# Delta-net decoder block: gate exponents from prefix sums broadcast by DMA instead of a TensorE product, and query products issued earlier

**Profiler page.** How to read it: one execution, slowest core, us unless ns; L and a number is a source line. 1 busy time by engine, 2 the same in 40 slices (tenths; PEclk the granted TensorE clock), 3 DMA queues, 4 the chain that set the end, 5 groups by cost and what they waited for, 6 DMA issues and landing times. The chain is left out here.

```text
span 3632.5 us, 64695 instructions
## 1 busy us (share of the span) xinstructions
PE 3452.5 (95%) x20328; PEld 2091.4 (58%) x20358; DVE 2213.2 (61%) x3984; ACT 1741.1 (48%) x4467; POOL 1674.0 (46%) x3100
## 2 busy tenths in 40 slices
PE   5899999999999999999999999999999999788997
PEld 4455566565666566665555555555666556555554
DVE  3555565555655566655555555555556555389987
ACT  2344444444444444444444444444444444366664
POOL 0455555555545455545455555555555555121221
PEclk9999999999999999999999999999999999899998
DMA  3211111112111111112111111121111111230000
GB/s 122 87 53 53 52 52 44 41 52 76 64 53 47 35 49 51 53 64 76 53 53 52 53 53 53 64 76 52 53 52 50 37 48 41 72 99 9 9 12 15
DMA packets 112329, 193.51 MB, mean 53 GB/s; under 512 B 54384, under 2 KB 54512, under 8 KB 101872
## 3 DMA queue, kind: packets, MB, share of 16 engines
q1 hardware_dynamic: 111984, 189.21, 15.4%
HBM read 172.39 MB, written 16.79 MB: 52 GB/s over the span
## 5 line engine op out<-in xcount | busy, mean ns | idle before, releaser
L502 PE MATMUL A<-xt,wqkv_sb 128*128 128x512 f32 x2048 | 995.8, 630 | 10.7 <-DMA cw<-in_convw 9.0
L1014 DVE SCALAR_TENSOR_TENSOR cv<-A,cw,cv 128x511 f32<-128x511 f32 (+2 forms) x768 | 573.8, 747 | 445.7 <-ACT cv L790 427.5
L502 PEld LDWEIGHTS A<-xt,wqkv_sb 128*128 128x128 f32 x2048 | 405.3, 203 | 444.7 <-issue 435.8
L1252 POOL TENSOR_TENSOR gle<-con,cur 128x512 f32<-128x512 f32 x128 | 135.1, 1077 | 1027.5 <-PE A L513 1027.5
L577 PE MATMUL A<-wout_sb,yT 128*128 128x512 f32 x1024 | 465.2, 597 | 11.1 <-ACT yT L858 11.1
L553 PE MATMUL A<-wz_sb,xt 128*128 128x512 f32 x1024 | 458.7, 596 | 13.4 <-DVE cv L1014 7.8
L1279 POOL TENSOR_TENSOR Xs<-Xs,Xd 128x126 f32<-128x126 f32 (+22 forms) x992 | 391.9, 395 | 77.8
L1276 POOL TENSOR_TENSOR Xd<-As,Xs 128x126 f32<-128x126 f32 (+22 forms) x992 | 383.7, 387 | 78.8 <-DVE As L1070 8.2
L804 ACT ACTIVATE th<-cv 128x512 f32<-128x512 f32 x256 | 161.3, 630 | 431.7 <-DVE cv L1014 431.7
L790 ACT ACTIVATE cv<-A,cw 128x512 f32<-128x512 f32 x256 | 175.4, 685 | 369.7 <-PE A L502 355.4
L553 PEld LDWEIGHTS A<-wz_sb,xt 128*128 128x128 f32 x1024 | 191.6, 191 | 249.4 <-issue 249.4
(11 more groups left out here) (183 smaller groups left out, 6383.3 us busy)
## 6 DMA issues: line engine op xcount, KB each, us to landing
wqkv_sb<-in_wqkv SPq DMA_DIRECT2D x64, 1024.0 KB, 6.5
wz_sb<-in_wz SPq DMA_DIRECT2D x32, 1024.0 KB, 7.1
wout_sb<-in_wout SPq DMA_DIRECT2D x32, 1024.0 KB, 6.1
wn<-in_wffn SPq DMA_DIRECT2D x32, 320.0 KB, 3.2
a_x<-in_x SPq DMA_DIRECT2D x4, 1024.0 KB, 5.2
xT_scratch<-xts SPq DMA_DIRECT2D x4, 1024.0 KB, 3.9
xt<-xT_scratch SPq DMA_DIRECT2D x4, 1024.0 KB, 4.9
b_xacc<-in_x SPq DMA_DIRECT2D x4, 1024.0 KB, 5.3
```

Source lines behind the costliest of these rows:

```text
L502: last = pe.matmul(slot(kind, m)[:, :], wqkv_sb[:, k, n * P:(n + 1) * P], xt[:, k, :], start=(k == 0), stop=(k == HC - 1))
L1014: ins = dve.scalar_tensor_tensor(o, slot(kind, m)[:, 0:T - j], cw[:, par, n, TAPS - 1 - j:TAPS - j], o, ALU.mult, ALU.add)
L1252: pool.tensor_tensor(gle[:, c % 2, :, :], le, per_head(cur[:, par, GLOG, c, :]), ALU.mult)\
```

**Starting point.**

- median of 3 runs: 3630.99 us (3623.95 to 3635.18)
- profiled execution, its own time: 3634.29 us
- its span in the profile: 3632.5 us
- mean granted TensorE clock: 0.965
- busy: PE, DVE, ACT, POOL: 3452.5, 2213.2, 1741.1, 1674.0 us
- busy in the 1000 us from 1000 to 2000: PE, DVE, ACT, POOL: 987.79, 593.16, 479.75, 507.03 us

**Task.**

```python
x = x + attn(layernorm(x)); x = x + cross(layernorm(x), ctx, ctx); x = x + ffn(layernorm(x))
# attn: qkv = silu(conv4(x @ W_qkv.T)); q, k to unit length per head
# y = o * silu(x @ W_z.T); y = y * rsqrt(mean(y * y) + 1e-6) * norm_w; out = y @ W_out.T
beta = jax.nn.sigmoid(b_raw)
g = -jnp.exp(A_log) * jax.nn.softplus(a_raw + dt_bias)
decay = jnp.exp(g)
def step(state, inp):
    q_t, k_t, v_t, b_t, d_t = inp
    state = state * d_t[..., None, None]
    Sk = jnp.einsum('bhi,bhij->bhj', k_t, state)
    delta = (v_t - Sk) * b_t[..., None]
    state = state + jnp.einsum('bhi,bhj->bhij', k_t, delta)
    o = jnp.einsum('bhi,bhij->bhj', q_t, state)
    return (state, o)
```

**Modification.** The exponents no longer come from a product for every pass. The first stage now makes, with four products for all passes, the running sums of the gates from the start of each block of 32 rows, one row for each chunk and head, and stores them in DRAM. Each pass loads them with four transfers that repeat a row over the 32 partitions of a block. VectorE takes the maximum of these rows and a per-partition sum within the block (`bounded`), and ScalarE takes the exponential of the difference, one instruction for each head with that sum as bias. GpSimd's masked gates and TensorE's `exponents` go. In the loop the query products move ahead of the merge of level 32, and the projections of the next pass' queries and the output products move forward into the places that became free; the order of VectorE and ScalarE follows.

```diff
@@ -48,7 +51,8 @@
 
     p, t = np.arange(P)[:, None], np.arange(P)[None, :]
     row, col = np.divmod(np.arange(BLK * HALF)[None, :], HALF)
-    tables = [p == t, p <= t, p > t, p >= 0 * t, row == 2 * col + p % 2]
+    tables = [p == t, p <= t, p >= 0 * t, row == 2 * col + p % 2, p > t, (p <= t) & (p // BLK == t // BLK)]
+    tables += [(p >= i * BLK) & (p <= t) for i in range(P // BLK)]
     return np.concatenate([np.asarray(a, np.float32) for a in tables], axis=1)
 
 
...
@@ -126,11 +134,16 @@
             for b in range(B):
                 sp.dma_start(xacc[:, b * NC:(b + 1) * NC, :], xv[b]).then_inc(s_x, 16)
                 sp.wait_ge(s_x, 16 * (b + 1))
+            sp.dma_start(tables[:, :], consts[:, CONST_COLS:CONST_COLS + GATE_COLS]).then_inc(s_con, 16)
             with sp.Fori(0, B) as b:
                 sp.wait_ge(s_xts, (b + 1) * NC + 1)
                 sp.dma_start(xT_dram[bass.ds(b, 1)].rearrange("a p n -> (a p) n"),
                              xts[:, :, :].rearrange("p a n -> p (a n)")).then_inc(s_store, 16)
-            sp.wait_ge(s_store, 16 * B + 1)
+            for b in range(B):
+                sp.wait_ge(s_ec, b + 1)
+                sp.dma_start(rows_dram[:, b * G:(b + 1) * G, :].rearrange("i n (m t) -> (n m) i t", t=P),
+                             since[:, b, :].rearrange("p (i t) -> p i t", t=P)).then_inc(s_store, 16)
+            sp.wait_ge(s_store, 2 * 16 * B + 1)
 
         @block.vector
         def _(dve):
...
@@ -209,9 +222,17 @@
                 last.then_inc(s_ab, 1)
 
             pe.wait_ge(s_gate, B + 1)
-            for i, m in enumerate((C_LE, C_ONE, C_GT)):
-                pe.matmul(ps_g[i][:, :], con[:, m * P:(m + 1) * P],
-                          gates(GLOG), start=True, stop=True).then_inc(s_cum, 1)
+            pe.wait_ge(s_con, 32)
+            flat_glog = glog[:, :, :].rearrange("p n m -> p (n m)")
+            for b in range(B):
+                if b >= 2:
+                    pe.wait_ge(s_ec, b - 1)
+                pe.matmul(ps_t[b % 2][:, :], flat_glog[:, b * P:(b + 1) * P], tables[:, G_ROWS * P:],
+                          start=True, stop=True).then_inc(s_cum, 1)
+            blocks, after = tables[:, G_BLK * P:(G_BLK + 1) * P], tables[:, G_GT * P:(G_GT + 1) * P]
+            upto, every = (con[:, m * P:(m + 1) * P] for m in (C_LE, C_ONE))
+            for i, table in enumerate((blocks, upto, every, after)):
+                pe.matmul(ps_g[i][:, :], table, flat_glog, start=True, stop=True).then_inc(s_cum, 1)
 
         @block.scalar
         def _(act):
...
@@ -236,30 +257,36 @@
             act.activation(flat(soft), flat(absu), ACT.Exp, scale=-1.0).then_inc(s_exp, 1)
             act.wait_ge(s_exp, B + 1)
             act.activation(flat(absu), flat(soft), ACT.Ln, bias=1.0).then_inc(s_ln, 1)
+            for b in range(B):
+                act.wait_ge(s_cum, b + 1)
+                act.activation(since[:, b, :], ps_t[b % 2][:, :], ACT.Copy, scale=-1.0).then_inc(s_ec, 1)
+            act.wait_ge(s_cum, B + 1)
+            act.activation(gates(GBLK), ps_g[0][:, :], ACT.Copy, scale=-1.0).then_inc(s_ec, 1)
             for i, kind in enumerate((EG, EGC, EGCG)):
-                act.wait_ge(s_cum, i + 1)
-                act.activation(gates(kind), ps_g[i][:, :], ACT.Exp).then_inc(s_ec, 1)
-            act.wait_ge(s_ec, 3)
+                act.wait_ge(s_cum, B + i + 2)
+                act.activation(gates(kind), ps_g[i + 1][:, :], ACT.Exp).then_inc(s_ec, 1)
+            act.wait_ge(s_ec, B + 4)
...
 BODY = [("z", 0, "av"), ("z", 1, "av"), ("pv", 0, "av"), ("pv", 1, "av"), ("z", 2, "av"), ("pv", 2, "av"), ("tv", 0, "v"),
-        ("z", 3, "av"), ("tv", 1, "v"), ("pv", 3, "av"), ("tv", 2, "v"), ("qn", 0, "v"), ("pk", 0, "av"), ("tv", 3, "v"),
-        ("pk", 1, "av"), ("qk", 0, "v"), ("tk", 0, "v"), ("qk", 1, "v"), ("tk", 1, "v"),
-        ("D", 0, "a"), ("D", 1, "a"), ("D", 2, "a"), ("D", 3, "a"), ("kk", 0, "v"), ("kk", 1, "v"), ("pk", 2, "av"),
-        ("yT", 0, "a"), ("out", 0, "v"), ("yT", 1, "a"), ("pk", 3, "av"), ("yT", 2, "a"), ("out", 1, "v"), ("out", 2, "v"),
+        ("z", 3, "av"), ("tv", 1, "v"), ("pv", 3, "av"), ("tv", 2, "v"), ("qn", 0, "v"), ("qk", 0, "v"), ("qk", 1, "v"),
+        ("pk", 0, "av"), ("pk", 1, "av"), ("tv", 3, "v"), ("tk", 0, "v"), ("tk", 1, "v"),
+        ("pk", 2, "av"), ("kk", 0, "v"), ("kk", 1, "v"), ("pk", 3, "av"),
+        ("yT", 0, "a"), ("yT", 1, "a"), ("out", 0, "v"), ("yT", 2, "a"), ("out", 1, "v"), ("out", 2, "v"),
         ("yT", 3, "a"), ("wq", 0, "a"), ("out", 3, "v")]
-NEXT = ("pk", "D", "tk", "kk")
-BANK = [0 if k == "wq" else sum(r != "wq" for r, _, _ in BODY[:u]) % 5 for u, (k, _, _) in enumerate(BODY)]
+NEXT = ("pk", "tk", "kk")
+OUTSIDE = {"qn": 3, "wq": 0}
+BANK = [OUTSIDE[k] if k in OUTSIDE else sum(r not in OUTSIDE for r, _, _ in BODY[:u]) % 5 for u, (k, _, _) in enumerate(BODY)]
 PLACE = {(k, n): u for u, (k, n, _) in enumerate(BODY)}
-UNITS = {"next": [u for u in BODY if u[0] in NEXT], "this": [u for u in BODY if u[0] not in NEXT]}
+GROUP = {"pk": "next", "tk": "next", "kk": "pair"}
+UNITS = {g: [u for u in BODY if GROUP.get(u[0], "this") == g] for g in ("next", "pair", "this")}
 UNIT = {(k, n): i for units in UNITS.values() for i, (k, n, _) in enumerate(units)}
-PASSES = B * G
...
@@ -427,10 +454,18 @@
                         sp.dma_start(w2q_dram.rearrange("p (q k) n -> p k q n", k=HC)[:, k, :, j * W2_ROWS:(j + 1) * W2_ROWS],
                                      wT[:, k, :].rearrange("p (q n) -> p q n", n=W2_ROWS)).then_inc(sem("wq_out"), 16)
 
+            def rows_of_gates(i):
+
+                for k in range(P // BLK):
+                    sp.dma_start(since[k * BLK:(k + 1) * BLK, :, :, :].rearrange("p c h t -> p (c h t)"),
+                                 rows_dram[k, i].partition_broadcast(BLK)).then_inc(sem("since_in"), 16)
+
             sp.dma_start(xt[:, :, :].rearrange("p a n -> p (a n)"), xT_dram[0]).then_inc(sem("xt_in"), 16)
             for i in range(PASSES):
                 b, g = divmod(i, G)
                 if i > 0:
+                    at(sp, "bounded", i - 1, 2, 2)
+                    rows_of_gates(i)
                     passed(i - 1, "pk", 3)
                 sp.dma_start(columns(0, 2 * KG), from_columns(g, 0, 2 * KG)).then_inc(sem("wk_in"), 16)
                 if b > 0 and g == 0:
...
@@ -506,13 +543,6 @@
 
             every, front, back = (0, 1, 2, 3), (0, 1), (2, 3)
 
-            def exponents(it, c, first=False):
-
-                fill(pe, it, "D", c, first)
-                at(pe, "gle", it, NC, c + 1)
-                pe.matmul(slot("D", c)[:, :], cst(C_GT), gle[:, c % 2, :, :].rearrange("p h n -> p (h n)"),
-                          start=True, stop=True).then_inc(full("D"), 1)
-
             def sums(it):
 
                 fill(pe, it, "qn", 0)
...
@@ -706,33 +735,31 @@
                 to_tokens(it, par, "tv", 2)
                 lower_32(it)
                 sums(it)
+                products(it, par, "qk", 0)
+                products(it, par, "qk", 1)
                 merge_32(it)
                 if not last:
                     projection(nxt, 0, every)
                 level_64(it, 0)
-                to_tokens(it, par, "tv", 3)
                 if not last:
                     projection(nxt, 1, every)
                 level_64(it, 1)
-                products(it, par, "qk", 0)
+                to_tokens(it, par, "tv", 3)
                 if not last:
                     to_tokens(nxt, par2, "tk", 0)
                 level_64(it, 2)
-                products(it, par, "qk", 1)
-                if not last:
-                    to_tokens(nxt, par2, "tk", 1)
 
                 at(pe, "X64", it, 2, 1)
                 was_read(pe, "v", it, "tv", HG - 1)
                 solve(it, 0)
                 if not last:
-                    exponents(nxt, 0)
-                    exponents(nxt, 1)
+                    to_tokens(nxt, par2, "tk", 1)
+                if not last:
+                    projection(nxt, 2, front)
                 at(pe, "X64", it, 2, 2)
                 state_update(it, par, 0)
                 if not last:
-                    exponents(nxt, 2)
-                    exponents(nxt, 3)
+                    projection(nxt, 2, back)
                 was_read(pe, "v", it, "qk", 1)
                 within(it, 0)
                 from_state(it, par, 1, 0)
...
@@ -744,29 +771,26 @@
                     products(nxt, par2, "kk", 1)
                 state_update(it, par, 1)
                 if not last:
-                    projection(nxt, 2, front)
+                    projection(nxt, 3, front)
                 within(it, 1)
                 y_to_channels(it, 0)
                 from_state(it, par, 2, 0)
                 if not last:
-                    projection(nxt, 2, back)
+                    projection(nxt, 3, back)
                 from_state(it, par, 2, 1)
                 solve(it, 2)
                 output(it, 0, front)
```

(160 more changed lines are left out.)

**Predicted.** TensorE was taken to set the time, idling 12 us in 1000. Terms: 3631 - 111 - 30 + 31 + 10, about 3531 us; the likeliest case was put at 3522 us for possible clock recovery, range 3470 to 3565.

**Outcome.** The edit cost 2.6% of the run time.

The changed kernel takes 3723.82 us (median, 3718.09 to 3730.11) where the kernel before takes 3631.68 us: the ratio is 1.0257, with a 95% interval of 1.0232 to 1.0282. It is slower by 92 us.

A forecast was written before the change was run, and what follows sets the result against it.

The forecast's parts named there:

- What was to leave: TensorE's loop: eight 128x512 matmuls a pass removed, 3.44 us a pass, 107 us over the 31 looped passes.
- 1 us a pass of new waits: Allowance in the loop for ScalarE's sixteen exponentials and VectorE's two added operations: 1 us a pass, 31 us added.
- the rate that it quotes: ScalarE's exponentials of 128x128 with bias: about 0.28 us apart, from twelve scaled copies of that size in 3.4 us.
- The way to the other side: Level copies delayed by VectorE's maximum and ScalarE's exponentials, TensorE waiting at half clock: 4.5 us a pass, about 3660 us.
- the gain at the merge: Query products cover most of TensorE's 1.40 us wait before the merge's second half: 1 us a pass, 30 us off.
- The query products ahead of the merge: 2 us of work covering most of TensorE's 1.40 us merge wait: 1 us a pass back, more if the clock holds.
- The gate stage: Ahead of the loop: row products, copies, stores and broadcast loads make this stage longer, 10 us added.
- the products ahead of the loop: Removed matmuls ahead of the loop: about 4 us off.

**Why the prediction was wrong.**

**The main cause.** The change put ScalarE's exponentials, 5.0 us a pass by the trace, ahead of the first taps of the next pass and of the level copies (a tap is the term of a convolution that ScalarE makes and VectorE adds to). Taps, VectorE's convolutions, the level copies and V, the scaled values, came late, and TensorE, which had almost never waited, waited for them. With nothing else changed but these exponentials put back to their old place in ScalarE's order, the kernel took 3587 us where the changed one takes 3724 us and the kernel before 3632 us. With the exponentials left in the new place but at half the time it took 3629 us, and with nearly none of them 3603 us. The traces show the same order by how late the first tap comes (medians of 31 passes of one execution each):

| kernel | us | exponentials ahead of the taps and level copies, us a pass | ScalarE idle ahead of the first and second tap, us | first tap behind the end of its projections, us |
|---|---|---|---|---|
| before | 3632 | 0 | 2.2, 1.2 | 0.1 |
| changed | 3724 | 5.0 | 0.0, 0.0 | 3.2 |
| at half the time | 3629 | 2.4 | 0.0, 0.0 | 1.9 |
| nearly none | 3603 | 1.05 | 0.0, 0.0 | 1.3 |
| put back to the old place | 3587 | 0 | 0.0, 0.15 | 0.8 |

**What was to leave did leave.** The forecast took 3.44 us of TensorE's products off each pass, 107 us in all. They are gone: TensorE's busy time fell by 65 us in spite of more time at the lower clock. But work removed from an engine shortens a kernel only as long as the others keep up, and the forecast said so and then priced this too low.

**The term that failed: 1 us a pass of new waits.** Measured, TensorE idles 5.79 us a pass after and 1.25 before, 4.5 us more. 3.1 us of that lie in the stretch of level 64: 1.18 ahead of a key transpose, 1.16 ahead of the last step of the level and 0.74 ahead of the first solve. Behind them the granted clock also fell to its lower level around the first solve, in 27 of 31 passes, which it never did before or with the exponentials put back; the forecast had no term for that. The size of ScalarE's work was nearly right (4.6 us forecast, where the rate that it quotes gives 4.5; 5.0 measured) and so was the place. What was not done is to set it against ScalarE's idle time at that very place. Already the kernel before had less than 5.0 us there, 2.2 us ahead of the first tap and 1.2 us ahead of the second, and the rest of the change took these away: with the exponentials put back, ScalarE idles 0.0 and 0.15 us there. The eight projections behind the merge of level 32 take 3.7 us in the new order where they took 6.0, so they are done 0.7 us before ScalarE has made its diagonal copies, where they had been done 2.1 us after. ScalarE was busy for 48% of the span, and that share tells nothing of one place. The Trainium skill, "ScalarE: Activation LUTs", in its rules for kernel authors, budgets about 0.3 us for each ACTIVATE with a pointer bias plus 0.83 ns per element, which for 128 elements is an estimate of 0.41 us; the trace has a duration of 0.388 us with starts 0.31 us apart, so by the measured spacing sixteen of them cost 5.0 us.

**The way to the other side was named and priced too low.** The forecast described ScalarE's exponentials delaying the level copies while TensorE waits and stays at the lower clock through more of the projections, 4.5 us a pass, at 3660 us (by its own terms 4.5 us a pass gives 3640 with the gain at the merge and 3670 without it). It gave every slower outcome together a chance of 0.04. The delay by the exponentials is the mechanism measured. Two parts of it are not: VectorE's maximum did not hold up the exponentials, as it ended about 2 us before ScalarE reached them, and VectorE then idled 5.29 us; and the projections behind the merge were at the lower clock for less time than before, not more.

**The query products ahead of the merge: more than forecast.** From the square sums to the end of the first step of level 64 a pass takes 9.1 us with these 2 us of products inside, and took 9.35 us without them. They cost nothing there; the forecast had put the gain at 1 us a pass. Its reason is only a small part of this: the wait of 1.40 us ahead of the merge stood in about half of the passes before and made 0.6 us a pass. The granted clock shows the rest: from the merge on it is at 0.50 (the lower level) for 2.3 us a pass where it was for 5.9, and the eight projections take 3.7 us at the median where they took 6.0. It fell, in both kernels, after a run of 32x32 and one-column products. Here is the lower clock of the changed kernel with TensorE busy all the time (window: PE, PEld, DVE, ACT, POOL busy, clock, DMA share, GB/s):

```profile
1536.00:1539.00 3.00, 3.00 (x100) 2.52 (x100) 3.00 (x3) 1.37 (x4) 0.00 (x0) 0.50 0.35 142
```

The changed kernel gave this back around the first solve, where it is at the lower clock for 4.7 us a pass behind the new waits. What the query products alone bring, with all else as before, was not run.

**The gate stage: nearly right.** 10 us were allowed for it, and 4 us counted off for the products ahead of the loop. The first pass starts 9.8 us later, at 139.1 instead of 129.3 us, so the net cost is 9.8 us and not 6.

**Why not all comes back with the exponentials in their old place.** That kernel gains 45 us on the kernel before, and the removed products alone should have given 107. In the chunk stage, where they stood, a pass takes 44.5 us without them (in an execution of 3609 us, the slowest of four) and took 44.0 us with them. The traces show what took their time: a wait of 0.84 us for the state of chunk 2 and of 1.4 us for the last normalised y, neither of which was there before. The reading is that the removed products, and the output product that was moved forward, had stood between dependent steps and kept TensorE busy while it would have waited. Taking the convolution out from ahead of the state update replaced the 0.84 us by an equal wait of the output product for its PSUM bank (3717 us for that alone on the changed kernel, 3589 us together with the exponentials moved back). That the 1.4 us come from the output product moved forward is read from the order and wasn't tried.

**What stays open.** Over a pass the changed kernel has 3.4 us less work, 4.5 us more idle time and about 0.5 us more from the clock, which makes +1.6 us where +2.4 was measured; the other 0.8 us lies in time that the trace shows as busy. Three groups right behind a new wait account for about as much: the transposes of y take 2.12 us a pass where they took 1.75, the keys' state products 2.86 where they took 2.60, and the first solve, with the exponentials put back, 1.16 where it took 0.89. Why a group behind a wait takes longer is not shown.

**What to carry to other kernels.**

Before an instruction is put into another engine's order, set its time against that engine's idle time at that very place, not against its share of the span, and take that idle time from the order as it will be after the change: ScalarE, busy for half of the time, had 3.4 us to give ahead of the two taps before, next to nothing once the projections came sooner, and was given 5, and this cost 137 us. In a kernel whose main engine hardly waits, don't count removed work as a full gain where it stands between two dependent steps: here 3.4 us of products left the chunk stage and 2.3 us of waits came.

**What the runs showed of the hardware.**

The same number of exponentials (512 values a partition for each chunk) takes 1.2 us in four instructions of 128x128 with a bias, and 0.6 us in one of 128x512. The lower clock came without idle time ahead of it: it was granted from about 1535 us on, after TensorE had gone through projections, 32x32 and one-column products without a gap, and it held at 0.50 while the engine was busy for 3.00 of 3.00 us; eight projections of 128x512 then took 5.38 us where the next eight took 3.70 at the full clock. Four transfers a pass that repeat rows of 8 KB over 32 partitions, 1 MB in all, raised the DMA share from 0.16 to 0.22, and the kernel with nearly no exponentials, which has them all, was 0.7% faster than the kernel before.
